# The beta of layer 2 joins its sample by DMA: a four-layer fp32 kernel on one core

## Chip, core and metric

The kernel runs on one core of a Trainium2 chip. The time is that of the whole program on the device, in microseconds (us). The engines are PE (matrix products), DVE (elementwise work on 128 partitions), ACT (activation functions), POOL (GpSimd) and SP (which issues DMAs). Each runs its own stream of instructions in order, and they meet through semaphores. A DMA can be issued by SP and ACT or by POOL; one issued by POOL can add to its destination instead of overwriting it. All DMAs use the same 16 DMA engines.

## The reference

Sixteen samples, each a 256 x 256 fp32 array x, pass through four layers. Every sample has its own expert index, time step dt, branch number and domain number.

```python
# layer 0: expert MLP of sample b
h = gelu(x @ Wi[e] + bi[e]); o = h @ Wo[e] + bo[e]
x = layernorm(o + x) * gamma0[e] + beta0[e]
# layer 1: one Euler step of a stencil over rows and columns
x = max(x + df(x, A_grid, B_grid) * dt, 0)
# layer 2: one of three branches (or none) by the sample's condition
out = {0: gelu(x @ w1_nr + b) @ w2_nr + b, 1: gelu(x @ w1_tsr + b) @ w2_tsr + b,
       2: gelu(gelu(x @ w1_sr + b) @ w2_sr + b) @ w3_sr + b}[c]
x = layernorm(x + out) * gamma + beta
# layer 3: adapter with a per-domain 64 x 64 product
hid = gelu(x @ down_W.T + down_b) @ expert_W[d].T + expert_b[d] + domain_emb[d]
x = layernorm(hid @ up_W.T + up_b + x) * ln_gamma + ln_beta
```

The term that the change is about is `* gamma + beta` of layer 2 together with `+ up_b` of layer 3: the kernel adds beta and up_b as one row, since both are added to x before layer 3's norm.

## The kernel before

A sample is held as two tiles of 128 rows and 256 columns, [128, 2, 256], so one elementwise instruction over a sample works on 128 x 512 numbers. The engines run a software pipeline: in one step PE works on layer 0 of sample n, on layer 1 of n-1, on layer 2 of n-2 and on layer 3 of n-3, and DVE and POOL work likewise with their own lags. Six steps are written out, the middle ones run in a loop over pairs (even and odd buffers), and five follow to drain. The order of each engine's instructions in a step is written by hand in `step(j, odd)`. In the drain, `keep_warm` fills PE with products whose results nobody reads.

The products of layers 0 and 2 are made of three passes with operands split in a high and a low part. ACT writes the high part (xT_hi, wi_hi, x2T_hi, hB_hi), DVE then the low one (xT_lo and wi_lo at L858 and L863, x2T_lo at L880, hB_lo at L889), and PE needs both. At a step's end PE does up_product (L1157, layer 3) and then layer2_out (L1027 into l2o_ps), which waits for hB_lo.

In a step DVE does, in this order: euler_step of layer 1 (L901), layer3_residual (L778, adds x3 to PE's up product), scaled0, the residual and statistics of layer 2 (L778, L784, L791), the stencil (L908 to L950), then `affine(2, ...)`: x3 = r * gamma (L807), x3 = x3 + beta (L811, the row B2_ROW of rows_sb, which already holds beta + up_b since L893). Then come the splits of the next sample's input, residual and statistics of layer 0, hidden_low (L889), two more splits and layer 3's multiply by gamma (L807 into y). x3 is read once more, by layer3_residual of the next step; layer 3's products use the normalised r, and fold gamma and beta in on ACT.

POOL computes the inverse deviations of the three norms and issues three accumulating DMAs per sample through `add_row` (L443), which add a row from device memory, broadcast to all partitions: the bias of layer 0 into x_sb, the bias of layer 2 into x2, and the beta of layer 3 into y. These are 256 KB each and follow one another in one queue. SP loads the weights: the loads of the next expert (1 MB each for wi and wo) start when DVE has done its last split, so the DMA engines work in waves, one per step. SP also moves the two edge rows of the stencil from one partition to another (edges to p_minus and p_plus), which PE's stencil products (L1165) wait for.

Of the kernel before, what the change touches and what calls it, by code (L numbers as in the profile page):

```python
# [43 lines left out]
ALU = mybir.AluOpType  # L44
# [3 lines left out]
P = 128  # L48
B, S, H = 16, 256, 256
# [19 lines left out]
TP0, TP1, TM0, TM1, IDENT = range(5)  # L69


LN_STEPS, LN_RESID, LN_STATS = {0: 9, 2: 7, 3: 2}, 1, {0: 5, 2: 5, 3: 1}
PREP_STEPS, PREP_ROWS = 19, 10
RSTD_STEPS, MEAN3 = {0: 1, 2: 3, 3: 5}, 1
SPLIT_STEPS = 1 + CHUNKS
# [26 lines left out]
def program(nc, x, xT, indices, dt, wi, wo, rows0, bias0, grids, w2, w2_sr, b2a, b2b, bias2, rows, beta3, cols2, w3, emb,  # L102
            down, down_b, up, consts, ends, out):
    ctx = ExitStack()
    with ctx:
        def sb(name, shape, dtype=F32):
            return ctx.enter_context(nc.sbuf_tensor(name, shape, dtype))
# [4 lines left out]
        def sem(name):  # L112
            return ctx.enter_context(nc.semaphore(name))
# [11 lines left out]
        cols2_sb = sb("cols2_sb", [P, 2, KT])  # L125
        b2a_sb = sb("b2a_sb", [P, NA])
        rows_sb = sb("rows_sb", [P, 5, H])
        down_sb = sb("down_sb", [P, KT, A3])
        down_b_sb = sb("down_b_sb", [P, 1])
        up_sb = sb("up_sb", [P, H])  # L130
# [10 lines left out]
        two = range(2)  # L141
# [43 lines left out]
        for buf, size in ((hA, NA), (x3[0], ST), (x3[1], ST), (y[0], ST), (y[1], ST), (r[3], ST)):  # L185
# [34 lines left out]
        split_act, w2_split_act = sem("split_act"), sem("w2_split_act")  # L220
        edges_act, edges_swapped = sem("edges_act"), sem("edges_swapped")

        x_bias_added, x2_bias_added, y_beta_added = (
            [sem(f"{n}{i}") for i in two] for n in ("x_bias_added", "x2_bias_added", "y_beta_added"))

        index_step, grid_step = sem("index_step"), sem("grid_step")
        ln_step = {k: sem(f"ln{k}_step") for k in (0, 2, 3)}
# [29 lines left out]
        def is_last(at):  # L257
            return isinstance(at.n, int) and at.n == B - 1
# [124 lines left out]
        def _(pool):  # L383
# [13 lines left out]
            def inverse_deviation(k, at):  # L397
                if not at.on:
                    return
                done, base = rstd_step[k], RSTD_STEPS[k] * at.n  # L400
                if k == 3:
                    pool.wait_ge(drain_step, DRAIN_STEPS * (at.n - DRAIN + 1))
                else:
                    wait(pool, ln_step[k], LN_STEPS[k] * at.n + LN_STATS[k])
                wait(pool, norm_act[k], ST * at.n)
                nc.gpsimd.tensor_tensor(mean_neg[k][:], mv[k][:, :, 0], minus_one[:], ALU.mult).then_inc(done, 1)
                nc.gpsimd.tensor_tensor(rstd[k][:], mv[k][:, :, 1], minus_half[:], ALU.pow).then_inc(done, 1)
                pool.wait_ge(done, base + 2)
                nc.gpsimd.tensor_tensor(shift[k][:], mean_neg[k][:], rstd[k][:], ALU.mult  # L409
                                        ).then_inc(done, RSTD_STEPS[k] - 2)  # L410
# [14 lines left out]
            def inverse_deviation3(at):  # L425
                if not at.on:
                    return
                if is_drained(at):
                    inverse_deviation(3, at)
                    return  # L430
                done, base = rstd_step[3], RSTD_STEPS[3] * at.n
                wait(pool, square3_act, ST * (at.n + 1))
                nc.gpsimd.tensor_tensor(veps3[:], square3[:], per_h[:], ALU.mult).then_inc(done, 1)
                pool.wait_ge(done, base + 2)
                nc.gpsimd.tensor_tensor(veps3[:], veps3[:], eps3_sb[:], ALU.add).then_inc(done, 1)
                pool.wait_ge(done, base + 3)
                nc.gpsimd.tensor_tensor(rstd[3][:], veps3[:], minus_half[:], ALU.pow).then_inc(done, 1)
                pool.wait_ge(done, base + 4)
                nc.gpsimd.tensor_tensor(shift[3][:], mean_neg[3][:], rstd[3][:], ALU.mult).then_inc(done, 1)
# [22 lines left out]
            def add_layer2_bias(at):  # L462
# [4 lines left out]
                pool.sem_inc(pool_passed, 1)  # L467
                add_row(x2[at.buf], bias2[bass.ds(c, 1)].rearrange("o h -> (o h)"), x2_bias_added[at.buf])

            def add_layer3_beta(at):  # L470
                if not at.on or is_last(at):
                    return
                pool.wait_ge(ln_step[3], LN_STEPS[3] * (at.n + 1))
                pool.sem_inc(pool_passed, 1)
                add_row(y[at.buf], beta3, y_beta_added[at.buf])

            def adapter_shift(at):
                if not at.on:
                    return
                wait(pool, l3_loaded[at.buf], 32 * (at.use + 1))  # L480
                wait(pool, exp_act, at.n)
                nc.gpsimd.tensor_tensor(shift3[:], w3_sb[at.buf][:, P:P + 1], emb_sb[at.buf][:], ALU.add
                                        ).then_inc(shift_done, 1)

            def step(j, odd):
                l0, _, l2, l3, ln3 = (At(j, odd, lag) for lag in range(1, 6))
                if is_last(l2):
                    mean3(ln3)
                    add_layer2_bias(l2)
                    inverse_deviation(2, l3)  # L490
                    inverse_deviation3(ln3)
                    adapter_shift(l3)
                    inverse_deviation(2, l2)
                    add_layer3_beta(ln3)
                    return
                add_layer0_bias(l0)
                if is_step(j, odd, 3):
                    split_layer2()
                if not is_last(l3):
                    inverse_deviation(2, l3)  # L500
                mean3(ln3)
                add_layer2_bias(l2)
                adapter_shift(l3)
                inverse_deviation3(ln3)
                inverse_deviation0(l0)
                add_layer3_beta(ln3)

# [226 lines left out]
        def _(dve):  # L734
# [155 lines left out]

            def add_layer2_beta():

                nc.vector.tensor_tensor(rows_sb[:, B2_ROW], rows_sb[:, B2_ROW], rows_sb[:, UP_ROW], ALU.add  # L893
                                        ).then_inc(up_bias_done, 1)

            def euler_step(at):

# [54 lines left out]

            def layer3_residual(at):
                dve.wait_ge(up_mm, at.n + 1)
                residual(3, at, up_ps, x3[at.buf])
                if is_drained(at):
                    drained_statistics(at)

            def step(j, odd):
                new, l0, ln0, l2, l3, ln3 = (At(j, odd, lag) for lag in range(6))  # L960
                if ln3.on and not ln0.on:
                    layer3_residual(ln3)
                if l2.on:
                    euler_step(l2)
                if l2.on and not ln0.on:
                    layer2_statistics(l3)
                    x2_low(l2)
                    hidden_low(l2)
                if ln3.on and ln0.on:
                    layer3_residual(ln3)  # L970
                if ln0.on:
                    scaled0(ln0)
                    layer2_statistics(l3)
                    stencil_rows(ln0)
                    if not is_step(j, odd, 3):
                        x2_low(l2)
                    stencil_columns(ln0)
                    if is_step(j, odd, 3):
                        split_layer2()
                        x2_low(l2)  # L980
                if l3.on:
                    if isinstance(l3.n, int) and l3.n == 0:
                        dve.wait_ge(w2_split_step, len(w2_raw))
                        dve.wait_ge(up_bias_done, 1)
                    affine(2, l3, rows_sb[:, G2_ROW], rows_sb[:, B2_ROW], x3[l3.buf])
                if l2.on and not ln0.on:
                    layer2_statistics(l2)
                if new.on:
                    split(new, range(CHUNKS) if not ln0.on else range(2))
                if is_step(j, odd, 1):  # L990
                    grid_factors()
                if l0.on:
                    dve.wait_ge(o_mm, l0.n + 1)
                    wait(dve, x_bias_added[l0.buf], 16 * (l0.use + 1))
                    residual(0, l0, o_ps, x_sb[l0.buf])
                if l0.on:
                    statistics(0, l0)
                    mean_variance(0, l0)
                    wait(dve, x_loaded[l0.buf], 32 * (l0.use + 1))
                    centred0(l0)  # L1000
                if ln0.on and new.on:
                    hidden_low(l2)
                    split(new, range(2, CHUNKS))
                if is_step(j, odd, 1):
                    halved_sums()
                if ln0.on and not new.on:
                    hidden_low(l2)
                if is_step(j, odd, 3):
                    add_layer2_beta()
                if ln3.on:  # L1010
                    dve.wait_ge(y_stored[ln3.buf], 16 * (ln3.use + 1))
                    if is_last(ln3):
                        last_affine(ln3)
                    else:
                        affine(3, ln3, rows_sb[:, G3_ROW], None, y[ln3.buf])
# [281 lines left out]
```

## Time and profile before

| | us |
|---|---|
| median of three runs | 401.46 (401.13 to 402.36) |
| profiled execution | 401.49 |
| its span, first to last instruction | 399.8 |
| PE busy | 370.1 |
| DVE busy | 334.5 |
| ACT busy | 247.4 |
| POOL busy | 132.8 |

The granted clock of PE is 0.98 of full speed over the span. A row of the profile names a line of the kernel, an engine and an operation; tiles stand by name with their buffer numbers left out, so x3 and x2 both read as "x", and l3_ps, x2t_ps and up_ps are parts of pair_ps. A timeline row gives the start, the duration and in brackets the idle time of the engine before it and what ended it. Durations of instructions that follow each other overlap a little; the distance between two starts is what an instruction costs. From about 137 to 352 us the pipeline is full. Before that it fills, after it drains.

### The profile page before, as it was taken

To read this page: it belongs to the slowest core of one execution; us is meant where nothing else is said; L and a number is where in the kernel's file an instruction comes from. 1 tells how busy PE (TensorE), PEld (TensorE's weight loads), DVE (VectorE), ACT (ScalarE), POOL (GpSimd) and SP (SyncE) were. 2 spreads that over 40 slices of the span, in tenths; PEclk is the share of its full clock that TensorE was granted. 3 is DMA by queue.
4 is the path that set the end of the run, shared out by engine and by line. 5 is a ranking of instruction groups with operands and counts; after the bars stand their busy time and mean duration, and the time that the engine had idled before them with its cause. 6 is when DMAs were issued, how large, how long until landed. Compare 5 with 4: busy or idle time off the path is not lost.

```text
span 399.8 us, 9006 instructions
## 1 busy us (share of the span) xinstructions
PE 370.1 (93%) x2342; PEld 324.8 (81%) x2343; DVE 334.5 (84%) x752; ACT 247.4 (62%) x601; POOL 132.8 (33%) x224
## 2 busy tenths in 40 slices
PE   7898995999999899999999999999999999987871
PEld 5886875989898798989898988888898989876750
DVE  1369999999769999999995999999995977987474
ACT  1545291757649494949495585858592855646552
POOL 0101161314325261616160434343330613443441
PEclk9898998999999999999999999999999999999997
DMA  7996890919139492939492585859490943212413
GB/s 216 334 375 230 272 331 7 322 30 324 27 98 273 142 271 81 294 97 293 104 291 71 193 208 184 216 173 228 169 232 0 297 104 61 56 33 54 88 28 105
DMA packets 31694, 69.07 MB, mean 173 GB/s; under 512 B 9266, under 2 KB 11826, under 8 KB 27570
## 3 DMA queue, kind: packets, MB, share of 16 engines
q1 hardware_dynamic: 24178, 55.39, 39.8%
q0 software_dynamic: 6768, 12.32, 18.6%
q10 hardware_dynamic: 720, 1.00, 0.7%
q8 instruction: 15, 0.25, 0.2%
q14 instruction: 13, 0.11, 0.1%
HBM read 64.48 MB, written 4.19 MB: 172 GB/s over the span
## 4 chain that ended last, share of the span: by engine, by line
PE 44%; DVE 22%; issue 13%; ACT 5%; POOL 2%; DMA 1%; DVEq 1%; ACTq 0%; SPq 0%; POOLq 0%
PE o_ps L1055 12%; PE h_ps L1027 11%; PE l2o_ps L1027 6%; PE l2h_ps L1027 4%; DVE wi_lo L863 3%; PE l2h_ps L1105 3%; DVE r L778 2%; PE pair_ps L1069 2%; PE l_ps L1165 2%; DVE stats L784 2%; PE l_ps L1166 2%; DVE f L829 1%; ACT r L549 1%; PE pair_ps L1142 1%; DMA p_plus<-edges 1%
## 5 line engine op out<-in xcount | busy, mean ns | idle before, releaser
L1055 PE MATMUL o_ps<-wo_sb,hT 128*128 128x256 f32 x512 | 118.3, 386 | 2.3 <-ACT hT L580 2.3
L1055 PEld LDWEIGHTS o_ps<-wo_sb,hT 128*128 128x128 f32 x512 | 96.2, 192 | 16.0 <-issue 2.6
L580 ACT ACTIVATE hT<-h_ps,wo_sb 128x256 f32<-128x256 f32 x128 | 51.9, 474 | 71.8 <-PE h_ps L1027 66.7
L1027 PE MATMUL h_ps<-xT_hi,wi_lo 128*128 128x256 f32 x256 | 73.7, 288 | 3.7 <-DVE wi_lo L863 2.9
L1027 PE MATMUL h_ps<-xT_hi,wi_hi 128*128 128x256 f32 x256 | 73.1, 286 | 0.0
L1027 PE MATMUL h_ps<-xT_lo,wi_hi 128*128 128x256 f32 x256 | 73.0, 285 | 0.0
L1027 PEld LDWEIGHTS h_ps<-xT_hi,wi_lo 128*128 128x128 f32 x256 | 49.8, 194 | 4.5 <-issue 4.4
L416 POOL TENSOR_TENSOR rstd<-mv,minus_half 128x2 f32<-128x2 f32 x16 | 11.1, 696 | 116.8 <-DVE mv L791 116.8
L1027 PEld LDWEIGHTS h_ps<-xT_lo,wi_hi 128*128 128x128 f32 x256 | 49.8, 194 | 0.1
L1027 PEld LDWEIGHTS h_ps<-xT_hi,wi_hi 128*128 128x128 f32 x256 | 49.7, 194 | 0.0
L549 ACT ACTIVATE r<-r,norm_shift,rstd 128x256 f32<-128x256 f32 x64 | 35.1, 605 | 9.8 <-POOL norm_shift L409 9.8
L863 DVE TENSOR_TENSOR wi_lo<-wi_sb,wi_hi 128x512 fp32r<-128x512 f32 x64 | 41.0, 684 | 0.0
L542 ACT ACTIVATE wi_hi<-wi_sb 128x512 fp32r<-128x512 f32 x64 | 36.7, 630 | 0.2
L443 POOL DMA_DIRECT2D y<-in_beta x15 | 13.7, 910 | 61.2 <-DVE y L807 60.9
L889 DVE TENSOR_TENSOR hB_lo<-hB,hB_hi 128x512 fp32r<-128x512 f32 x16 | 11.0, 690 | 20.5 <-ACT hB_hi L669 20.4
L662 ACT ACTIVATE hB<-l2h_ps,b2b_sb 128x256 f32<-128x256 f32 x32 | 13.4, 470 | 21.0 <-issue 12.9
L784 DVE BATCH_NORM_STATS2 stats<-r 128x6 f32<-128x256 f32 x64 | 24.1, 418 | 1.1
L1064 PE MATMUL h_ps<-zero_sb 128*128 128x256 f32 x86 | 23.0, 410 | 1.7 <-POOL stats L393 1.7
L858 DVE TENSOR_TENSOR xT_lo<-xT_sb,xT_hi 128x512 fp32r<-128x512 f32 x16 | 11.0, 685 | 16.0 <-ACT xT_hi L537 16.0
L1027 PE MATMUL l2h_ps<-x2T_hi,w_lo 128*128 128x256 f32 x64 | 20.2, 315 | 4.4 <-DVE x2T_lo L880 4.3
L1027 PE MATMUL l2o_ps<-w_hi,hB_lo 128*128 128x256 f32 x64 | 19.7, 308 | 3.0 <-DVE hB_lo L889 2.9
L443 POOL DMA_DIRECT2D x_sb<-in_bias x16 | 14.2, 885 | 21.2 <-DMA rows_sb<-in_rows 12.9
(135 smaller groups left out, 883.1 us busy)
## 6 DMA issues: line engine op xcount, KB each, us to landing
wo_sb<-in_wo SPq DMA_DIRECT2D x15, 1028.0 KB, 9.2
wi_sb<-in_wi SPq DMA_DIRECT2D x15, 1024.0 KB, 6.0
xT_sb<-in_xT SPq DMA_DIRECT2D x16, 256.0 KB, 2.6
x_sb<-in_x SPq DMA_DIRECT2D x16, 256.0 KB, 9.7
rows_sb<-in_rows SPq DMA_DIRECT2D x16, 256.0 KB, 11.1
x_sb<-in_bias POOLq DMA_DIRECT2D x16, 256.0 KB, 10.0
x<-in_bias POOLq DMA_DIRECT2D x16, 256.0 KB, 6.8
y<-in_beta POOLq DMA_DIRECT2D x15, 256.0 KB, 9.4
```

The costliest lines, as they stand in the source:

```text
L416: nc.gpsimd.tensor_tensor(rstd[0][:], mv[0][:, :, 1], minus_half[:], ALU.pow).then_inc(rstd_step[0], 1)
L443: nc.gpsimd.dma_start(target[:].rearrange("p s h -> p (s h)"), row.partition_broadcast(P), accum_op=ALU.add).then_inc(signal, 16)
L542: nc.scalar.activation(wi_hi[:, :, cols], wi_sb[:, :, cols], ACT.Copy).then_inc(split_act, 1)
L549: nc.scalar.activation(r[k][:, s], r[k][:, s], ACT.Identity, bias=shift[k][:, s:s + 1], scale=rstd[k][:, s:s + 1]).then_inc(norm_act[k], 1)
L580: nc.scalar.activation(hT[at.buf][:, it, :], h_ps[:, it % 4, :], ACT.Gelu, bias=wo_sb[at.buf][:, BI + it:BI + it + 1]).then_inc(h_act, 1)
L662: nc.scalar.activation(hB[:, k, :], l2h_ps[:, k, :], ACT.Gelu, bias=b2b_sb[at.buf][:, k:k + 1]).then_inc(l2b_act, 1)
L784: nc.vector.bn_stats(stats[k][:, s, 0:6], r[k][:, s]).then_inc(done, 1)
L863: nc.vector.tensor_tensor(wi_lo[:, :, cols], wi_sb[:, :, cols], wi_hi[:, :, cols].bitcast(F32), ALU.subtract).then_inc(split_step, 1)
L1027: mm = nc.tensor.matmul(target, lhs, rhs, start=(n == 0), stop=(n == len(passes) - 1))
L1055: mm = nc.tensor.matmul(o_ps[:, s, :], hT[at.buf][:, it, s * P:(s + 1) * P], wo_sb[at.buf][:, it * H:(it + 1) * H], start=(it == 0), stop= ...
L1064: nc.tensor.matmul(h_ps[:, 0, :], zero_sb[:, 0:P], zero_sb[:], start=True, stop=True)
L1105: mm = nc.tensor.matmul(l2h_ps[:, m, :], w2_sr_sb[:, k, m * P:(m + 1) * P], hA[:, k, :], start=(k == 0), stop=(k == NA - 1))
```

## The change

The second instruction of affine(2), the add of the row at L811, is dropped for all samples but the last. In its place POOL issues an accumulating DMA into x3. Its source is a new tile in SBUF, beta2_sb [128, 2, 256], which holds beta + up_b twice on every partition, so nothing is read from device memory and nothing is broadcast. The tile is filled once: add_layer2_beta on DVE (in step 3) makes three adds of 128 x 256 in place of one. The new function on POOL, of the same name, waits until affine(2) has made its multiply, and signals x3_beta_added when the transfer has landed; layer3_residual on DVE waits for that besides its wait for PE. Layer 2 counts six signals per sample on ln_step instead of seven.

```diff
-LN_STEPS, LN_RESID, LN_STATS = {0: 9, 2: 7, 3: 2}, 1, {0: 5, 2: 5, 3: 1}
+LN_STEPS, LN_RESID, LN_STATS = {0: 9, 2: 6, 3: 2}, 1, {0: 5, 2: 5, 3: 1}
...
+        beta2_sb = sb("beta2_sb", [P, ST, H])
...
+            def add_layer2_beta(at):
+                if not at.on or is_last(at):
+                    return
+                if isinstance(at.n, int) and at.n == 0:
+                    pool.wait_ge(up_bias_done, ST)
+                pool.wait_ge(ln_step[2], LN_STEPS[2] * (at.n + 1))
+                pool.sem_inc(pool_passed, 1)
+                nc.gpsimd.dma_start(x3[at.buf][:].rearrange("p s h -> p (s h)"),
+                                    beta2_sb[:].rearrange("p s h -> p (s h)"), accum_op=ALU.add
+                                    ).then_inc(x3_beta_added[at.buf], 16)
...
                     adapter_shift(l3)
+                    add_layer2_beta(l3)
                     inverse_deviation(2, l2)
...
                 inverse_deviation3(ln3)
+                add_layer2_beta(l3)
                 inverse_deviation0(l0)
...
-                nc.vector.tensor_tensor(rows_sb[:, B2_ROW], rows_sb[:, B2_ROW], rows_sb[:, UP_ROW], ALU.add
-                                        ).then_inc(up_bias_done, 1)
+                for target in (beta2_sb[:, 0], beta2_sb[:, 1], rows_sb[:, B2_ROW]):
+                    nc.vector.tensor_tensor(target, rows_sb[:, B2_ROW], rows_sb[:, UP_ROW], ALU.add
+                                            ).then_inc(up_bias_done, 1)
...
                 dve.wait_ge(up_mm, at.n + 1)
+                if not is_last(at):
+                    wait(dve, x3_beta_added[at.buf], 16 * (at.use + 1))
                 residual(3, at, up_ps, x3[at.buf])
...
-                        dve.wait_ge(up_bias_done, 1)
-                    affine(2, l3, rows_sb[:, G2_ROW], rows_sb[:, B2_ROW], x3[l3.buf])
+                    affine(2, l3, rows_sb[:, G2_ROW], rows_sb[:, B2_ROW] if is_last(l3) else None, x3[l3.buf])
```

On DVE, in an even step of the loop, affine(2) stood as two rows before the split of xT (ISA and REGISTER_ALU rows only set registers or wait):

```order
L950 SCALAR_TENSOR_TENSOR w<-w_end,dt_sb,w 128x2x2 [waits prep_step]
L806 REGISTER_ALU
L807 TENSOR_TENSOR x3_0<-r2,rows_sb 128x512 [waits norm2_act]
L810 REGISTER_ALU
L811 TENSOR_TENSOR x3_0<-x3_0,rows_sb 128x512 [waits ln2_step]
L857 ISA
L858 TENSOR_TENSOR xT_lo<-xT_sb,xT_hi 128x512 [waits split_act]
```

```order
L965 SCALAR_TENSOR_TENSOR w<-w_end,dt_sb,w 128x2x2 [waits prep_step]
L820 REGISTER_ALU
L821 TENSOR_TENSOR x3_0<-r2,rows_sb 128x512 [waits norm2_act]
L871 ISA
L872 TENSOR_TENSOR xT_lo<-xT_sb,xT_hi 128x512 [waits split_act]
```

Now the split follows the multiply at once. Further up in DVE's stream of the same step, ahead of layer3_residual, there was a wait for PE's up product alone, and now there are two waits:

```order
L243 ISA [waits up_mm]
L778 TENSOR_TENSOR r3<-pair_ps,x3_1 128x512 [waits ln3_step]
L826 REGISTER_ALU
L828 ISA [waits rstd0_step]
L829 SCALAR_TENSOR_TENSOR f<-f,rstd0,rows0_sb0 128x256 [waits ln0_step]
```

```order
L244 ISA [waits up_mm]
L244 ISA [waits x3_beta_added1]
L792 TENSOR_TENSOR r3<-pair_ps,x3_1 128x512 [waits ln3_step]
L840 REGISTER_ALU
L842 ISA [waits rstd0_step]
L843 SCALAR_TENSOR_TENSOR f<-f,rstd0,rows0_sb0 128x256 [waits ln0_step]
```

The rest of DVE's step stands behind the second wait. On POOL, in the same step, layer 3's shift was followed by layer 0's inverse deviation (rstd0), and now the new DMA stands between them, with its wait for the multiply:

```order
L437 TENSOR_TENSOR rstd3<-veps3,minus_half 128x2 [waits rstd3_step]
L438 REGISTER_ALU
L439 TENSOR_TENSOR norm_shift3<-mean_neg3,rstd3 128x2 [waits rstd3_step]
L243 ISA
L416 TENSOR_TENSOR rstd0<-mv0,minus_half 128x2 [waits ln0_step]
L443 DMA y1<-in_beta3 128x512 [waits ln3_step]
```

```order
L438 TENSOR_TENSOR rstd3<-veps3,minus_half 128x2 [waits rstd3_step]
L439 REGISTER_ALU
L440 TENSOR_TENSOR norm_shift3<-mean_neg3,rstd3 128x2 [waits rstd3_step]
L476 ISA
L478 DMA x3_0<-beta2_sb 128x512 [waits ln2_step]
L244 ISA
L417 TENSOR_TENSOR rstd0<-mv0,minus_half 128x2 [waits ln0_step]
L444 DMA y1<-in_beta3 128x512 [waits ln3_step]
```

POOL's other rows keep their places.

## Rows read from the trace of the kernel before

**Rows 1.** The page: busy shares, the last chain by engine, one DMA issue.

```profile
PE 370.1 (93%) x2342; PEld 324.8 (81%) x2343; DVE 334.5 (84%) x752; ACT 247.4 (62%) x601; POOL 132.8 (33%) x224
...
PE 44%; DVE 22%; issue 13%; ACT 5%; POOL 2%; DMA 1%; DVEq 1%; ACTq 0%; SPq 0%; POOLq 0%
...
y<-in_beta POOLq DMA_DIRECT2D x15, 256.0 KB, 9.4
```

**Rows 2.** Two steps: length, busy PE, PEld, DVE, ACT, POOL; clock, DMA share, GB/s.

```profile
264.54:284.96 20.42, 20.15 (x137) 17.87 (x136) 19.84 (x47) 14.85 (x37) 7.93 (x13) 1.00 0.69 196
309.98:335.00 25.02, 25.02 (x165) 22.34 (x164) 20.02 (x46) 16.31 (x41) 7.93 (x13) 1.00 0.56 163
```

**Rows 3.** PE's waits, 137 to 352 us (total, times, longest), then PE's timeline twice.

```profile
PE l2o_ps L1027 <- DVE hB_lo L889: 1.2, 4, 0.3
...
261.27 0.70 PE L1157 MATMUL pair_ps<-up_sb,hid 64*128 64x256 f32 x4
262.30 0.38 PE L1027 MATMUL l2o_ps<-w_hi,hB_lo 128*128 128x256 f32 x1 [0.33 <-DVE hB_lo L889]
...
134.91 0.70 PE L1157 MATMUL pair_ps<-up_sb,hid 64*128 64x256 f32 x4
135.54 0.38 PE L1027 MATMUL l2o_ps<-w_hi,hB_lo 128*128 128x256 f32 x1
```

**Rows 4.** PE's timeline at the first stencil product of the step before 137 us.

```profile
132.99 0.70 PE L1165 MATMUL l_ps<-p_plus,const_sb 128*128 128x256 f32 x2 [1.31 <-DMA p_plus<-edges]
```

**Rows 5.** DVE's timeline: affine(2) and the split behind it, then layer3_residual.

```profile
169.28 0.68 DVE L807 TENSOR_TENSOR x<-r,rows_sb 128x512 f32<-128x512 f32 x1
170.00 0.69 DVE L811 TENSOR_TENSOR x<-x,rows_sb 128x512 f32<-128x512 f32 x1
170.61 0.69 DVE L858 TENSOR_TENSOR xT_lo<-xT_sb,xT_hi 128x512 fp32r<-128x512 f32 x1
...
178.31 0.68 DVE L778 TENSOR_TENSOR r<-pair_ps,x 128x512 f32<-128x512 f32 x1
```

**Rows 6.** Timelines of ACT and of DVE ahead of PE's row at 262.30.

```profile
260.46 0.64 ACT L669 ACTIVATE hB_hi<-hB 128x512 fp32r<-128x512 f32 x1
...
261.47 0.69 DVE L889 TENSOR_TENSOR hB_lo<-hB,hB_hi 128x512 fp32r<-128x512 f32 x1
```

**Rows 7.** POOL's timeline: layer 0's inverse deviation.

```profile
174.38 0.69 POOL L416 TENSOR_TENSOR rstd<-mv,minus_half 128x2 f32<-128x2 f32 x1 [5.71 <-DVE mv L791]
```

**Rows 8.** Drain: DVE's and POOL's timeline; POOL's DMAs issued 371 to 376, us to landing.

```profile
369.97 0.68 DVE L807 TENSOR_TENSOR y<-r,rows_sb 128x512 f32<-128x512 f32 x1
...
371.26 0.91 POOL L443 DMA_DIRECT2D y<-in_beta  x1 [6.76 <-DVE y L807]
...
y<-in_beta POOLq DMA_DIRECT2D x1, 256.0 KB, 3.9
x<-in_bias POOLq DMA_DIRECT2D x1, 256.0 KB, 5.5
```

**Rows 9.** Two stretches, columns as in rows 2; the DMA share is last but one.

```profile
172.60:177.30 4.70, 4.65 (x29) 3.58 (x29) 4.38 (x11) 1.96 (x5) 0.69 (x1) 1.00 0.00 2
...
131.00:131.50 0.50, 0.50 (x6) 0.49 (x5) 0.47 (x2) 0.23 (x1) 0.00 (x0) 1.00 0.21 70
```

**Rows 10.** Drain, timelines of DVE and POOL: multiply and residual of samples 13 and 14.

```profile
365.28 0.69 DVE L807 TENSOR_TENSOR x<-r,rows_sb 128x512 f32<-128x512 f32 x1
...
370.76 0.69 DVE L778 TENSOR_TENSOR r<-pair_ps,x 128x512 f32<-128x512 f32 x1
...
380.81 0.68 DVE L807 TENSOR_TENSOR x<-r,rows_sb 128x512 f32<-128x512 f32 x1
...
385.38 0.69 DVE L778 TENSOR_TENSOR r<-pair_ps,x 128x512 f32<-128x512 f32 x1 [0.26 <-PE pair_ps L1157]
...
386.90 0.27 DVE L840 BATCH_NORM_AGGREGATE mv<-stats 128x2 f32<-128x9 f32 x2
...
387.08 0.93 POOL L482 TENSOR_TENSOR shift<-w_sb,emb_sb 128x1 f32<-128x1 f32 x1
```

More of the change, by code:

```diff
@@ L221, in program @@
         edges_act, edges_swapped = sem("edges_act"), sem("edges_swapped")
-        x_bias_added, x2_bias_added, y_beta_added = (
-            [sem(f"{n}{i}") for i in two] for n in ("x_bias_added", "x2_bias_added", "y_beta_added"))
+        x_bias_added, x2_bias_added, x3_beta_added, y_beta_added = (
+            [sem(f"{n}{i}") for i in two] for n in ("x_bias_added", "x2_bias_added", "x3_beta_added", "y_beta_added"))
         index_step, grid_step = sem("index_step"), sem("grid_step")
```

## The prediction, made before the changed kernel ran

> **What bounds the kernel now.** I read the page's busy shares first: PE 93%, DVE 84%, POOL 33%. Then the chain that ended last, by engine: PE 44%, DVE 22% [rows 1]. Two engines share the path, so a shorter DVE pays only where PE waits for DVE, and an average does not tell where that is. So I cut the steady part into steps, from one layer3_residual on DVE to the next. There are two kinds. Where the sample's layer-2 branch has two products, a step takes 20.42 us: DVE is busy for 19.84 of it and PE for 20.15. Where it has three, a step takes 25.02 us, PE is busy for all of it and DVE for 20.02 [rows 2]. In the second kind DVE work is free. In the first, DVE sets the pace and PE loses 0.27 us.
>
> What PE waits for there is the decisive row: between 137 and 352 us PE waits for nothing except hB_lo from DVE, four times, 1.2 us in all, at most 0.3 each [rows 3]. From 69.5 to 132 us the same view is empty. There remain one wait of 1.3 us, at 132.99, for the edge rows p_plus, which come by DMA [rows 4], and the drain after 352 us.
>
> **What is removed.** Fifteen times the second add of affine(2). It starts at 170.00, the next instruction at 170.61; because it needs the multiply's result it starts 0.72 after the multiply does, where neighbours follow each other at 0.61 [rows 5]. Without it the split of xT comes 0.72 us sooner (170.61 - 169.28 = 1.33, less one pitch of 0.61). DVE loses 15 x 0.72 = 10.8 us of work. The question is how many of these reach PE.
>
> Take the two-product step with PE's wait before 262.30 [rows 3]. hB_lo starts on DVE at 261.47, and its input hB_hi had ended on ACT at 260.46 + 0.64 = 261.10 [rows 6]. DVE was late by 0.37; being 0.72 sooner it would find hB_hi not ready, and start when ACT is done, some 0.05 for the signal. So the step gains about 0.3, and ACT is late next. PE's own limit is close behind: up_product begins at 261.27, and where no wait follows it takes 0.63 (134.91 to 135.54), so PE could go on at 261.90, 0.40 sooner than it did [rows 3]. Four such steps at 0.3 make the **gain 1.2 us**. The bounds are 0 and 1.6 (4 x 0.40); I take 1.2, since ACT's row stands nearer than PE's. Nine tenths of the 10.8 us stay on DVE as idle time.
>
> **What is added, steady part.** POOL issues one more 256 KB accumulating DMA per step, from beta2_sb. POOL is free there: it idles 5.71 us, until 174.38, for the mean and variance of layer 0 [rows 7]. Behind the new wait stand inverse_deviation0, fed by DVE instructions that follow affine(2), and add_layer3_beta, later still; neither could start sooner. The issue itself, 0.9 us of POOL as for y [rows 8], is hidden in that idle time. When does it land? No row shows this SBUF-to-SBUF form; the nearest is the y DMA of the drain, on the same queue, of the same size, accumulating too. It starts 0.61 after its affine ends (369.97 + 0.68 = 370.65, then 371.26) and lands 3.9 later [rows 8]. So the multiply's end at 169.28 + 0.68 = 169.96 gives a start at 170.6 and a landing at 174.5. The reader, layer3_residual, stood at 178.31 [rows 5] and now comes at 177.6: 3.1 us to spare. From 172.6 to 177.3 all DMA engines are idle, share 0.00 [rows 9], so the transfer falls into a hole between two load waves. Cost 0 while a landing takes less than 177.6 - 170.6 = 7.0 us.
>
> The Trainium skill speaks against such a DMA ("SBUF — State Buffer", the summary of rules): one issued by GpSimd under VectorE work is starved of descriptors while VectorE is in its 2x/4x modes, and the hardware queue is advised. The y DMA of rows 8 has DVE's residual and statistics beside it and still lands in 3.9, so the trace shows none of this here. By the page's figures for a copy (0.62 us alone, 3.1 beside it), an estimate, the landing would come 2.5 us later, still in time in the steady part.
>
> **The edges.** The new packets may stand in the way of the edge rows. At 132.99 PE waits 1.3 us for p_plus already [rows 4]. The new transfer of that step comes while its load wave still drains: the share of the DMA engines is 0.21 from 131.0 to 131.5 [rows 9], with p_plus still on its way. Bounds 0 and 1.3, as much again as full queues cost now; I take **0.3**, nearer the lower end, because little is left to collide with. In the two-product steps PE shows no wait for p_plus [rows 3] and the queues are empty as the new packets begin: 0.
>
> **Start.** add_layer2_beta makes three 128x256 adds in place of one, once, at 70 us: two more, each under the 0.69 of a 128x512 add [rows 5]. PE waits for nothing from 69.5 to 132, and the first removed add gives 0.72 back within the same step. Cost 0, 1.4 at most if that cover is gone.
>
> **Drain.** Here the distance shrinks. Sample 13: the multiply ends at 365.28 + 0.69 = 365.97, start 366.6, landing 370.5; its residual stood at 370.76 [rows 10]: in time by 0.2. Sample 14: the multiply ends at 380.81 + 0.68 = 381.49, start 382.1, landing 386.0; its residual stood at 385.38. DVE **stands for 0.7 us** there, with drained_statistics(14) and affine(2) of sample 15 behind it. The variance then reaches POOL at 386.90 + 0.27 + 0.7 = 387.9, but POOL is at the y DMA and the adapter's shift until 387.08 + 0.93 = 388.0 anyway [rows 10]. Cost 0 to 0.1. If the landing takes 5.5, as the bias DMA of the drain does [rows 8], sample 13 is 1.3 late and sample 14 2.3, of which POOL hides 0.8: up to 1.5 us. I take 0, by the y row, since POOL computes nothing right behind these issues, as with y.
>
> **Sum.** The profiled execution took 401.49 (span 399.8 and 1.7 around it), against a median of 401.46. 401.49 - 1.2 + 0.3 + 0 + 0 = 400.6, which is 0.2% faster; a measurement of this kernel tells about 0.3% (1.2 us) from no change.
>
> **Rivals.**
> Full gain. PE's own limit is reached in all four steps, the edges lose nothing, and DVE's lead brings the load waves (SP issues them after DVE's last split) forward: -1.6 to -1.8, so 399.7 to 399.9. Against it stands ACT's row, only 0.37 ahead [rows 6].
> Nothing is won. The edges take back about what hB_lo gives, 401.2 to 401.8. For it: the 1.3 us wait shows that this DMA is on PE's path already.
> Slower. The SBUF-to-SBUF form lands later than y. Above 4.2 us sample 13's residual is late; at 5.5 the drain costs 1.5: 401.49 - 1.2 + 0.3 + 1.5 = 402.1. Above 7.0 DVE stands in every two-product step as well. At 9.4, y's median with load waves beside it [rows 1], that is 2.4 us in some seven steps, 0.7 of it paid by the removed add: 12 more, and some 6 in the drain, 419. Against it: the hole in the DMA share [rows 9].
> By the rule on descriptors, as a mechanism of this kernel: every landing 2.5 us later, samples 13 and 14 late by 2.3 and 3.2, of which 0.8 is hidden: 402.5 to 403.5.
>
> **Numbers.** Forecast case, 400.0 to 401.2: 0.45. Full gain: 0.28. Nothing won: 0.15. Slower rivals: 0.12, of which 0.03 by the rule on descriptors and 0.03 for a landing above 7.0. The range 399.7 to 402.1 leaves out about a fifth. Faster by over 0.3% (below 400.26): the full gain and the lower edge of the forecast case, 0.34. Slower by over 0.3% (above 402.66): 0.08. Within: 0.58.
>
> **What would show it.** Right: PE's wait for hB_lo between 137 and 352 us gone, DVE instead waiting for hB_hi in the two-product steps, which last 20.1; landings of the new DMA near 3.9 us; no wait of DVE for them before the drain, and one of about 0.7 us at sample 14's residual; the wait for p_plus 1.3 to 1.9. Wrong: a DVE row that waits for the new DMA in the steady part, two-product steps still of 20.42, or a longer drain.

## The result and the profile after

| | before | after |
|---|---|---|
| median | 402.0 (400.77 to 404.06, 20 runs) | 400.64 (398.33 to 402.24, 20 runs) |
| ratio, 95% interval | | 0.9955 [0.9939, 0.9972] |
| profiled execution, its span | 401.49, 399.8 | 399.56, 397.9 |

The ratio is 0.45% in favour of the change, or 1.8 us of 402.0 (interval 1.1 to 2.5); the medians of the table differ by 1.4. The forecast was 400.6, within 399.7 to 402.1.

The page of the kernel after, against [rows 1]: busy shares, the last chain, the new DMA among the costly groups.

```profile
PE 369.7 (93%) x2342; PEld 324.6 (82%) x2343; DVE 325.5 (82%) x739; ACT 247.3 (62%) x601; POOL 144.4 (36%) x239
...
PE 70%; DVE 7%; ACT 4%; DMA 3%; issue 3%; POOL 2%; ACTq 0%; SPq 0%; DVEq 0%; POOLq 0%
...
L478 POOL DMA_DIRECT2D x<-beta_sb x15 | 13.6, 910 | 31.9 <-DVE x L821 26.9
```

DVE is busy for 9.0 us less, POOL for 11.6 more, and the span is only 1.9 shorter. The last chain went from PE 44% and DVE 22% to PE 70% and DVE 7%: DVE has left the path almost wholly.

The same two steps as in [rows 2], with the same columns:

```profile
262.76:282.87 20.11, 20.11 (x137) 17.85 (x135) 19.25 (x45) 14.86 (x37) 8.88 (x14) 1.00 0.78 212
307.89:332.91 25.02, 25.02 (x165) 22.34 (x163) 19.35 (x45) 16.31 (x41) 8.87 (x14) 1.00 0.65 174
```

The two-product step went from 20.42 to 20.11, and PE is now busy for all of it. The three-product step is 25.02 as before, though DVE does 0.67 us less in it. PE's waits from 137 to 352 us, one row in [rows 3], are an empty list now. What stands behind that is on DVE. The first row below is from DVE's waits of the kernel before, the next two from those of the kernel after, all from 137 to 352 us (total, times, longest):

```profile
DVE hB_lo L889 <- ACT hB_hi L669: 8.6, 3, 2.9
```

```profile
DVE hB_lo L903 <- ACT hB_hi L683: 11.6, 10, 2.9
DVE r L792 <- PE o_ps L1071: 7.9, 4, 2.3
```

DVE found hB_hi not ready three times before and ten times after: it now waits for ACT where PE waited for DVE. The same place in the step as in [rows 3] and [rows 6], in the timelines of ACT, DVE and PE after:

```profile
259.01 0.64 ACT L683 ACTIVATE hB_hi<-hB 128x512 fp32r<-128x512 f32 x1
259.68 0.69 DVE L903 TENSOR_TENSOR hB_lo<-hB,hB_hi 128x512 fp32r<-128x512 f32 x1 [0.31 <-ACT hB_hi L683]
259.83 0.70 PE L1173 MATMUL pair_ps<-up_sb,hid 64*128 64x256 f32 x4
260.52 0.38 PE L1043 MATMUL l2o_ps<-w_hi,hB_lo 128*128 128x256 f32 x1
```

hB_hi ends at 259.65 and hB_lo starts at 259.68, 0.03 later. Before, DVE was 0.37 late. From up_product to layer2_out PE takes 0.69 where it took 1.03, with 0.63 as its own limit [rows 3]. Over the four steps that distance fell from 0.97, 1.00, 1.03 and 0.97 to between 0.67 and 0.69.

How long the middle lasts, I measure from PE's first stencil product of one step to the same one nine steps later (PE's timeline; first of before, then of after):

```profile
153.14 0.60 PE L1165 MATMUL l_ps<-p_plus,const_sb 128*128 128x256 f32 x2
350.42 0.60 PE L1165 MATMUL l_ps<-p_plus,const_sb 128*128 128x256 f32 x2
```

```profile
152.62 0.60 PE L1181 MATMUL l_ps<-p_plus,const_sb 128*128 128x256 f32 x2
348.33 0.60 PE L1181 MATMUL l_ps<-p_plus,const_sb 128*128 128x256 f32 x2
```

The middle takes 197.28 before and 195.71 after, 1.57 less. Of the other 0.3 of the span's 1.9, the time ahead of 153 us gave 0.52 and the drain took 0.2 back. The 0.52 comes mostly from the edge rows in the step before 137 us, where PE waited 1.31 before [rows 4]:

```profile
132.48 0.70 PE L1181 MATMUL l_ps<-p_plus,const_sb 128*128 128x256 f32 x2 [0.66 <-DMA p_plus<-edges]
```

The new DMA itself, by its line over the whole span (time from issue to landing, and who waited for it), and in POOL's timeline with layer 0's inverse deviation behind it, as [rows 7]:

```profile
who waited for it (us, times):
  DVE r L792: 0.3, 1
...
DMA to landing us min/median/max: 3.2/3.3/4.7
```

```profile
170.08 0.91 POOL L478 DMA_DIRECT2D x<-beta_sb  x1 [1.92 <-DVE x L821]
173.17 0.71 POOL L417 TENSOR_TENSOR rstd<-mv,minus_half 128x2 f32<-128x2 f32 x1 [2.18 <-DVE mv L805]
```

It lands in 3.3 us, and POOL is free 2.18 us before the inverse deviation may start. DVE waits for it once in the program, in the drain. There DVE's residuals of samples 13 and 14, against [rows 10]:

```profile
368.71 0.69 DVE L792 TENSOR_TENSOR r<-pair_ps,x 128x512 f32<-128x512 f32 x1
...
383.47 0.69 DVE L792 TENSOR_TENSOR r<-pair_ps,x 128x512 f32<-128x512 f32 x1 [0.33 <-DMA x<-beta_sb]
```

### The profile page after: what moved, and what is told of

Read it like the earlier page. It is cut to its first block, busy times and chain, and to the rows that moved or that the text cites. A ratio compares the mean times of both kernels' runs of the same rounds, so it can differ in the third digit from the quotient of the medians.

```text
span 397.9 us, 9024 instructions
## 1 busy us (share of the span) xinstructions
PE 369.7 (93%) x2342; PEld 324.6 (82%) x2343; DVE 325.5 (82%) x739; ACT 247.3 (62%) x601; POOL 144.4 (36%) x239
## 4 chain that ended last, share of the span: by engine, by line
PE 70%; DVE 7%; ACT 4%; DMA 3%; issue 3%; POOL 2%; ACTq 0%; SPq 0%; DVEq 0%; POOLq 0%
PE o_ps L1071 21%; PE h_ps L1043 17%; PE l2o_ps L1043 7%; PE l2h_ps L1043 6%; PE l_ps L1181 3%; PE l_ps L1182 3%; PE l2h_ps L1121 3%; PE pair_ps L1085 3%; PE pair_ps L1158 2%; PE pair_ps L1173 2%; DMA wi_sb<-in_wi 2%; ACT r L563 1%; DMA p_plus<-edges 1%; POOL rstd L408 1%; PE h_ps L1080 1%
## 5 line engine op out<-in xcount | busy, mean ns | idle before, releaser
L1071 PE MATMUL o_ps<-wo_sb,hT 128*128 128x256 f32 x512 | 116.6, 382 | 0.7 <-ACT hT L594 0.7
L1071 PEld LDWEIGHTS o_ps<-wo_sb,hT 128*128 128x128 f32 x512 | 95.0, 190 | 13.9 <-issue 1.2
L1043 PEld LDWEIGHTS h_ps<-xT_hi,wi_lo 128*128 128x128 f32 x256 | 49.7, 194 | 6.9 <-issue 6.2
L1043 PEld LDWEIGHTS h_ps<-xT_lo,wi_hi 128*128 128x128 f32 x256 | 49.7, 194 | 0.1
L1043 PEld LDWEIGHTS h_ps<-xT_hi,wi_hi 128*128 128x128 f32 x256 | 49.7, 194 | 0.0
L1080 PE MATMUL h_ps<-zero_sb 128*128 128x256 f32 x86 | 23.8, 422 | 1.7 <-POOL stats L394 1.7
L478 POOL DMA_DIRECT2D x<-beta_sb x15 | 13.6, 910 | 31.9 <-DVE x L821 26.9
```

Source lines behind the costliest of these rows:

```text
L478: nc.gpsimd.dma_start(x3[at.buf][:].rearrange("p s h -> p (s h)"), beta2_sb[:].rearrange("p s h -> p (s h)"), accum_op=ALU.add).then_inc(x ...
L1043: mm = nc.tensor.matmul(target, lhs, rhs, start=(n == 0), stop=(n == len(passes) - 1))
L1071: mm = nc.tensor.matmul(o_ps[:, s, :], hT[at.buf][:, it, s * P:(s + 1) * P], wo_sb[at.buf][:, it * H:(it + 1) * H], start=(it == 0), stop= ...
L1080: nc.tensor.matmul(h_ps[:, 0, :], zero_sb[:, 0:P], zero_sb[:], start=True, stop=True)
```

## The experiments

"Middle" below is the stretch just described, from PE's sixth to its fifteenth start of the stencil products. Two executions of the kernel before gave 197.28 and 197.02 for it, two of the changed one 195.71 and 195.77.

**Only the removal** (drop_add). The kernel before with the add left out for all samples but the last, and no DMA.

```diff
-LN_STEPS, LN_RESID, LN_STATS = {0: 9, 2: 7, 3: 2}, 1, {0: 5, 2: 5, 3: 1}
+LN_STEPS, LN_RESID, LN_STATS = {0: 9, 2: 6, 3: 2}, 1, {0: 5, 2: 5, 3: 1}
...
-                    affine(2, l3, rows_sb[:, G2_ROW], rows_sb[:, B2_ROW], x3[l3.buf])
+                    affine(2, l3, rows_sb[:, G2_ROW], rows_sb[:, B2_ROW] if is_last(l3) else None, x3[l3.buf])
```

> The kernel before without the second add of affine(2) for samples 0 to 14, and without any DMA in its place, so beta + up_b is missing from x3 there. Theory (DVE paced the two-product steps, and ACT's hB_hi paces them now; the new DMA costs next to nothing): two-product steps of 20.1 us as in the changed kernel, span within 0.5 us of the changed kernel's 397.9, ratio to before about 0.995; the wait for p_plus in the step before 137 us as short as in the changed kernel (0.7 against 1.3), since DVE's lead alone would bring the load wave forward. Rival (the DMA costs something in the steady part, through the queues): this kernel is 1 us or more faster than the changed one. Rival (the shorter wait for p_plus has to do with the DMA or with chance): it is 1.3 here.

Measured: 0.9953 [0.9931, 0.9975], middle 195.75. That is the changed kernel's middle to 0.04 us, so the fifteen DMAs, the wait on DVE and POOL's issues cost nothing there. DVE's wait for hB_hi reads as in the changed kernel:

```profile
DVE hB_lo L889 <- ACT hB_hi L669: 12.0, 10, 2.9
```

**Only the addition** (zeros_dma). The changed kernel with the add kept on DVE (VectorE), and a tile of zeros as the DMA's source.

```diff
-LN_STEPS, LN_RESID, LN_STATS = {0: 9, 2: 6, 3: 2}, 1, {0: 5, 2: 5, 3: 1}
+LN_STEPS, LN_RESID, LN_STATS = {0: 9, 2: 7, 3: 2}, 1, {0: 5, 2: 5, 3: 1}
...
-                for target in (beta2_sb[:, 0], beta2_sb[:, 1], rows_sb[:, B2_ROW]):
-                    nc.vector.tensor_tensor(target, rows_sb[:, B2_ROW], rows_sb[:, UP_ROW], ALU.add
+                for target in (beta2_sb[:, 0], beta2_sb[:, 1]):
+                    nc.vector.tensor_tensor(target, rows_sb[:, UP_ROW], rows_sb[:, UP_ROW], ALU.subtract
...
-                    affine(2, l3, rows_sb[:, G2_ROW], rows_sb[:, B2_ROW] if is_last(l3) else None, x3[l3.buf])
+                    affine(2, l3, rows_sb[:, G2_ROW], rows_sb[:, B2_ROW], x3[l3.buf])
```

> The add stays on VectorE, and the accumulating DMA is issued as well, from a tile of zeros, behind the add; layer3_residual waits for it. It prices the DMA alone. Theory: two-product steps of 20.42 us again, PE's waits for hB_lo of 1.2 us back; the landing comes 0.7 later than in the changed kernel, still over 2.5 us ahead of its reader in the steady part; in the drain sample 13 about on time and sample 14 late by 1.0, mostly hidden: 0 to 0.7 us above before, ratio 1.000 to 1.002. Rival (the gain of the changed kernel comes from the DMA side): this kernel is faster than before too. Rival (the DMA costs in the steady part): 1 us or more slower than before.

Measured: 1.0021 [1.0004, 1.0038], middle 197.40, within 0.12 of the first trace of before and 0.38 of the second. PE's wait of [rows 3] is there again (137 to 352 us):

```profile
PE l2o_ps L1046 <- DVE hB_lo L903: 1.4, 5, 0.3
```

So the gain belongs to the add that is gone, and nothing in the DMA's timing gives any. The program as a whole was a little slower (0.2 to 1.5 us by the interval). The middle does not hold more than 0.4 of that. In the drain DVE stands 1.1 us for the landing at sample 14, as expected, but from the end of the middle to the end of the span the trace takes 49.7 us, between the 49.4 and 50.5 of the two executions of before. So the trace does not show where the rest is, and that stays open.

**The changed kernel again** (changed_again).

> The changed kernel once more, as the neighbour of the other runs and for a second trace. Theory: ratio to before 0.993 to 0.998; two-product steps of 20.1 us; landings of the new DMA of 3.2 to 3.5 us; the wait for p_plus in the step before 137 us near 0.7 if DVE's lead makes it, anywhere from 0.3 to 1.5 if it is chance.

Measured: 0.9964 [0.9945, 0.9984], middle 195.77, landing 3.3 in the median (3.2 to 4.3). The result holds on another occasion.

**Still less DVE work** (less_vectore). The changed kernel without one more 128 x 512 product in the stencil's preparation, so the stencil's centre term is not scaled by f.

```diff
-                nc.vector.tensor_tensor(uv[:, 1], guv[:, 1], f[:], ALU.mult).then_inc(prep_step, 1)
+                nc.vector.tensor_tensor(uv[:, 1], guv[:, 1], f[:], ALU.mult).then_inc(prep_step, 2)
                 dve.wait_ge(factor_act, at.n + 1)
-                nc.vector.tensor_tensor(w[:], w[:], f[:], ALU.mult).then_inc(prep_step, 1)
```

> The changed kernel with one more 128x512 instruction taken from VectorE in every step: the product w*f of layer 1 (the centre term of the stencil) is left out. Theory (ACT's hB_hi, and 0.07 us behind it PE's own work, limit the two-product steps now): nothing more is won in the steady part, DVE's wait for hB_hi in two-product steps grows from 0.31 to 0.9 us, span within 0.5 us of the changed kernel, ratio to before 0.993 to 0.997. Rival (DVE still sets the pace): seven steps times 0.6, 4 us less, ratio 0.985.

Measured: 0.9959 [0.994, 0.9978], middle 195.74, so nothing more is won. In the step shown above, DVE's wait for hB_hi grew from 0.31 to 0.80:

```profile
258.41 0.69 DVE L903 TENSOR_TENSOR hB_lo<-hB,hB_hi 128x512 fp32r<-128x512 f32 x1 [0.80 <-ACT hB_hi L683]
```

DVE's work is off the path, and a shorter DVE only waits longer for ACT.

**More DVE work in the kernel before** (before_plus). One more 128 x 512 add behind affine(2), into a tile that nobody reads.

```diff
                     affine(2, l3, rows_sb[:, G2_ROW], rows_sb[:, B2_ROW], x3[l3.buf])
+                    nc.vector.tensor_tensor(spare[:], gq[:], gc[:], ALU.add)
```

> The kernel before with one more 128x512 add on VectorE behind affine(2), into a tile that nobody reads. Theory (DVE sets the pace of the two-product steps of before, PE that of the three-product steps): 0.61 us more in each of the five two-product steps in which PE waited or nearly waited for hB_lo, some of it in the other two: 3.0 to 3.8 us, the steady part 200.3 to 201.1, ratio 1.007 to 1.010. Rival (PE or the DMA waves set the pace): no change.

Measured: 1.0109 [1.0079, 1.0138], middle 200.80, 3.5 to 3.8 longer. PE's waits (137 to 352 us), and the two-product step shown above, here from one stencil product to the next:

```profile
PE l2o_ps L1029 <- DVE hB_lo L890: 4.9, 6, 0.9
...
261.93:282.98 21.05, 20.13 (x136) 17.84 (x135) 20.47 (x47) 14.84 (x37) 7.95 (x13) 1.00 0.67 190
```

From one layer3_residual to the next (267.61 to 288.65), as in [rows 2], the step takes 21.04. It grew by 0.62, about one pitch (0.61), where taking an add away gave 0.31. DVE did set the pace of these steps, and on the way down the pace changes hands halfway.

**The kernel before again** (before_again), for the wait of [rows 4].

> The kernel before once more, for a second trace of it. Four other kernels have shown waits for p_plus, in the step before 137 us, of 0.2, 0.2, 0.3 and 0.4 us, the changed kernel 0.7, and the kernel before 1.3. Theory A (DVE's lead shortens it): about 1.3 here again. Theory B (it varies from run to run, whatever the kernel): below 0.8 here. By either, the steady part, from the stencil product at 153 us of before to that at 350, takes 197.3 us, against 195.7 in the changed kernel, and PE's waits for hB_lo there sum to 1.2.

Measured: 0.9978 [0.9954, 1.0003] for one and the same kernel. In the row of PE's timeline that read 1.31 in the first trace:

```profile
132.07 0.70 PE L1165 MATMUL l_ps<-p_plus,const_sb 128*128 128x256 f32 x2 [0.24 <-DMA p_plus<-edges]
```

In this step PE waits for p_plus 1.31 and 0.24 us in the two executions of before, 0.66 and 0.26 in those of the changed kernel, 0.17 without the DMA and 0.16 with the DMA of zeros. In the second execution of before PE also waits 0.42 for p_plus one step later, at 152.80. The two executions of before differ by 1.07 in this step, and the longest wait is one without the DMA, so no cost of the DMA shows here. Whether a shorter DVE shortens this wait a little, these few executions can't tell.

**Two DMAs, one after the other** (two_dmas). The second adds zeros and is issued when the first has landed; DVE's residual waits for the second.

```diff
                 nc.gpsimd.dma_start(x3[at.buf][:].rearrange("p s h -> p (s h)"),
                                     beta2_sb[:].rearrange("p s h -> p (s h)"), accum_op=ALU.add
+                                    ).then_inc(x3_first_added[at.buf], 16)
+                pool.wait_ge(x3_first_added[at.buf], 16 * (at.use + 1))
+                pool.sem_inc(pool_passed, 1)
+                nc.gpsimd.dma_start(x3[at.buf][:].rearrange("p s h -> p (s h)"),
+                                    none2_sb[:].rearrange("p s h -> p (s h)"), accum_op=ALU.add
                                     ).then_inc(x3_beta_added[at.buf], 16)
```

> The changed kernel with a second accumulating DMA, of zeros, that is issued when the first has landed; layer3_residual waits for the second. It doubles the landing. Theory (the landing is free as long as it stays under the distance to the reader, 7.4 us after the issue in the two-product steps): 3.3 + 0.6 + 3.3 = 7.2 us after the first issue, so DVE waits 0 to 0.2 us per step in the steady part and it stays within 0.7 us of 195.7; the drain pays, sample 12 by 0.9, 13 by 3.0 and 14 by 3.6 less what lies beside other work: 3 to 6 us more than the changed kernel, ratio to before 1.003 to 1.012. Rival (two DMAs, or the POOL time of the second, hold the steady part up): over 0.5 us more in each of seven steps, so 3.5 us more on top.

Measured: 1.0129 [1.0087, 1.017], while the middle takes 196.01: only 0.3 more. DVE's waits for the second landing, first from 137 to 350 us, then from 350 us on (total, times, longest):

```profile
DVE r L799 <- DMA x<-none_sb: 1.4, 1, 1.4
...
DVE r L799 <- DMA x<-none_sb: 8.2, 3, 4.1
```

The one wait in the middle is at 157.58, in the first step behind the filling. There the second DMA started 4.98 us after the first (148.95 to 153.93) and not the 3.9 (3.3 + 0.6) that I had reckoned, and PE waits 0.2 for hB_lo in the step after. From 180 to 350 us DVE does not wait for the second landing at all.

The spare time that the prediction worked out for the middle is real from 180 us on and smaller just behind the filling, and the drain pays for a late landing. It took about 7 us more, beyond the 3 to 6 that I expected, because each sample's stand pushes the next one's multiply back too: counted from the end of the middle, sample 14's multiply starts 3.5 us later than in the changed kernel (382.11 - 348.16 against 378.82 - 348.33).

**Another source** (row_source). The changed kernel with layer 3's beta row in device memory, broadcast, as the source, so beta + up_b of layer 2 is not added (one execution).

```diff
-                                    beta2_sb[:].rearrange("p s h -> p (s h)"), accum_op=ALU.add
+                                    beta3.partition_broadcast(P), accum_op=ALU.add
```

> The changed kernel with the source of the new DMA in device memory, one row broadcast to all partitions, as the bias DMAs have it (it adds layer 3's beta in place of layer 2's beta and up_b). It measures one thing, the landing: theory, that the source in SBUF makes the 0.6 us between 3.3 here and 3.9 for y in the drain of before: landings of 3.8 to 4.0 us where the queues are empty. Rival (the place in the program makes it): 3.3.

Measured: 400.35, middle 195.66, sample 14's residual stands for 1.28. The landing, from the view of the line:

```profile
DMA to landing us min/median/max: 4.1/4.3/4.9
```

That is above the expected 3.8 to 4.0, and clear of the rival's 3.3. So the tile in SBUF makes the landing 1.0 us shorter, which only the drain can notice. Whether the device memory or the broadcast makes the 1.0, this run does not separate.

**Sample 14 on VectorE** (sample14_on_vectore). The changed kernel, with the one add whose DMA is waited for back on VectorE.

```diff
-                if not at.on or is_last(at):
+                if not at.on or is_drained(at):
...
+                    if is_drained(l3) and not is_last(l3):
+                        dve.wait_ge(ln_step[2], LN_STEPS[2] * (l3.n + 1))
+                        nc.vector.tensor_tensor(x3[l3.buf][:], x3[l3.buf][:],
+                                                rows_sb[:, B2_ROW].unsqueeze(1).to_broadcast([P, ST, H]), ALU.add
+                                                ).then_inc(x3_added_here, 1)
```

> The changed kernel with the add of sample 14 back on VectorE, so that no DMA is waited for at that sample's residual, where DVE stood 0.33 us in the changed kernel. Theory (POOL is busy there anyway, so the stand is hidden, and the add on VectorE lies beside DVE's wait for PE): span within 0.4 us of the changed kernel but for PE's clock in the drain, ratio to before 0.993 to 0.999; that wait is gone from DVE's list. Rival (the stand is on the path of the drain): 0.3 us or more are won from the residual of sample 14 to the end of the span.

Measured: 0.9956 [0.9939, 0.9973], the changed kernel's own ratio. DVE's residuals of samples 14 and 15 here:

```profile
383.21 0.69 DVE L793 TENSOR_TENSOR r<-pair_ps,x 128x512 f32<-128x512 f32 x1 [0.26 <-PE pair_ps L1181]
...
389.98 0.69 DVE L793 TENSOR_TENSOR r<-pair_ps,x 128x512 f32<-128x512 f32 x1 [0.26 <-PE pair_ps L1181]
```

They are 6.77 apart, and in the changed kernel 6.72 (383.47 to 390.19). The stand of 0.33 is hidden, and of the versions tried that add the whole beta none beats the changed one.

## Why the prediction was right, and where it was not

**What bounds the kernel, and the gain: right.** The gain term was 1.2, from four steps at 0.3 that end when ACT's hB_hi does. In the trace the distance from up_product to layer2_out shrank by 1.25 over those four steps and by 0.07 in one more (0.75 to 0.68, at 175 us), 1.3 in all. The middle shrank by 1.3 to 1.6, by which trace of before is taken. Of the 1.57, the remaining 0.26 is at 173 us, where the products that wait for p_plus began somewhat later and took somewhat longer in the first trace of before; its row lists no wait, and the second trace of before does not have it. The next to be late was ACT, as foreseen: the ten waits for hB_hi, and less_vectore with nothing more to win. The larger gain of the first rival, by PE's own limit of 0.63, was not reached: 0.67 to 0.69 is what ACT leaves.

**The addition in the middle: right in cost, the landing mis-sized.** I took 3.9 from the drain's y DMA [rows 8], and the new one took 3.3. By row_source the difference is the source: from a broadcast row of device memory the same DMA takes 4.3. So 0.6 too much, on the safe side. It starts 0.61 after the multiply's end, as y's did. The cost of zero is shown by drop_add. The 3.1 us to spare hold for the full pipeline: two_dmas shows that just behind the filling there is less.

As for the rule of the Trainium skill ("SBUF — State Buffer", the summary of rules) on GpSimd's DMAs under VectorE, this trace shows none of the starving: 3.3 to 3.5 per landing from 137 to 352 us (up to 4.1 in the second execution), beside a DVE that is busy for 19.25 of 20.11 us. The same page of the Trainium skill narrows the rule in its section "Who interferes with whom": tensor_tensor, an elementwise operation on two inputs, was not seen to stall DMAs. The rows agree with that: behind the issue at 170.08 DVE runs TENSOR_TENSOR rows until 171.88, and then the statistics of layer 0. In which mode DVE works no row shows, so the rule itself is not tested here.

**The edges: the step that failed.** I charged 0.3, with 1.3 as the upper end, on the ground that PE waits 1.31 for p_plus already and the new packets come into the same queues. The new DMA does land latest in the filling of the pipeline (up to 4.7 us against 3.3), but p_plus is not later for it: 0.66, 0.26 and 0.16 with it, 1.31, 0.24 and 0.17 without it. The 1.31 of [rows 4] was the high draw of two. Without this term the sum would have been 401.49 - 1.2 = 400.3, and the profiled execution's further 0.5 ahead of 153 us is mostly this wait, which came out shorter; that the change made it so is not shown, as the two executions of before differ by more.

**The start: right.** PE's list of waits from 69.5 to 132 us is empty after as before, so the three adds that fill the tile cost it nothing.

**The drain: right in cost, with the margins mis-sized by the landing.** Sample 13 was forecast in time by 0.2; with the faster landing (at 367.75) it had 0.96 to spare. Sample 14 was to stand for 0.7 and stood for 0.33, hidden as expected: POOL was at the adapter's shift until 386.76 (385.71 + 1.05) and DVE's variance ended at 385.25 (384.99 + 0.26):

```profile
384.99 0.26 DVE L854 BATCH_NORM_AGGREGATE mv<-stats 128x2 f32<-128x9 f32 x2
...
385.71 1.05 POOL L494 TENSOR_TENSOR shift<-w_sb,emb_sb 128x1 f32<-128x1 f32 x1
```

For landings later than y's the prediction charged sample 14's lateness alone (2.3 less 0.8 is its 1.5, with sample 13 at 1.3 left out). By two_dmas the latenesses add, so its slower cases were priced too low.

**The size and the chances.** By the ratio the time moved by 1.8 us (1.1 to 2.5), where the sum moved by 0.9. That 400.64 lies so near to 400.6 is in part luck: the sum starts from 401.49, while the kernel before took 402.0 beside the changed one. The measured ratio on the sum's own start would give 399.7, at the lower end of the range. I had given 0.58 to a change within 0.3% and 0.34 to more; the ratios 0.9955 and 0.9964 lie just beyond 0.3%, so the likelier of the two did not come. The edges term accounts for 0.3 of the difference. What lies between the 1.3 to 1.6 of the middle and the 1.8 of the ratio is inside the interval and stays open. "Nothing is won" fell with the edges, and the slower rivals with the landing of 3.3: two_dmas shows its mechanism at the price of a second landing.

## What to carry to other kernels

Read what the bounding engine waits for in each kind of step: 10.8 us of work went from DVE and 1.3 to 1.6 came back, because only the steps with a row in PE's waits could give more than 0.1, and only up to the next engine, 0.37 behind. An accumulating DMA is free where its reader stands more than one landing behind its issue, so look for the places where that distance shrinks, the drain above all. A wait that one execution shows once should not become a term of the sum before a second execution shows it too.

## What the runs showed of the hardware that was not expected

An accumulating DMA of 256 KB from a tile in SBUF lands in 3.3 us, against 4.3 from a broadcast row of device memory at the same place. By the fit in the Trainium skill ("DMA: Bandwidth & Descriptors", "Anatomy of one DMA") such a size would take 2.6 us, an estimate; the measured values stand above it.

The drain is less steady than the middle. In some executions PE's granted clock fell there for a while (from drop_add's windows, columns as in [rows 2], the clock last but two):

```profile
355.00:358.00 3.00, 0.90 (x6) 0.50 (x5) 2.96 (x10) 1.46 (x4) 2.52 (x5) 1.00 0.00 0
...
359.00:360.00 1.00, 1.00 (x4) 0.82 (x3) 1.00 (x3) 0.97 (x3) 0.84 (x3) 0.50 0.94 162
```

PE was busy for 0.90 of 3.00 us and then ran at 0.50, the 1.2 GHz level; the changed kernel had 1.80 busy in the same stretch and 1.00 granted from 355 to 362 us. From one stencil product to the next, drop_add took 19.99 there and the changed kernel 19.09. The kernel before did either: 19.08 in its first execution, at a granted clock of 1.00 from 355 to 370 us, and 19.85 in its second, at 0.63 from 360 to 362 us. So it comes without the change too. Differences of half a per cent between these kernels are therefore read from the middle as well as from the whole.
